# All column tiles of the first graph layer multiplied in fp32 with the tile stationary, in 18 tile slots

### Which function is being tuned?

```python
def gnn0(h, adj, W1, b1, W2, b2):
    h = (h @ W1.T + b1) @ W2.T + b2
    A = adj + eye(4096)
    r = rowsum(A) ** -0.5
    return (r[:, None] * A * r[None, :]) @ h

def gnn1(x, adj, W, b):
    d = where(rowsum(adj) > 0, rowsum(adj) ** -0.5, 0)
    return relu((d[:, None] * adj * d[None, :]) @ x @ W + b)

h = maximum(layernorm(x), 0);  x = x + gnn0(h, adj, ...)     # layer 0
h = maximum(layernorm(x), 0);  x = x + gnn1(h, adj, ...)     # layer 1
```

### What was edited?

All 28 column tiles are multiplied by `col`; `colT`, `hi`, `lo`, `uh`, `ul`, `s`, `sfold`, `sred` and `add1` are gone, with their buffers. The split parts of layer 1 (`ohi`, `olo`, `olov`) stay. GpSimd sums no tiles any more (12 before); VectorE sums 27 (17 before) and TensorE nine (seven before). There are 18 slots of 1 MB instead of 12; the low parts still lie over slots 0 to 12, and the layer 1 buffers Yparts and hi lie over the five further ones, so ScalarE waits for the last reader of those before it first writes there. Loads of tiles fall from 89 to 81 (64 first ones, and the repeats), and the eight groups are finished in another order. The copy `turned` goes from VectorE to ScalarE, and ten of the 16 low parts of layer 1 are now made by VectorE and six by GpSimd (six and ten before). All five order lists are new.

```diff
-SLOTS = 12
+SLOTS, MORE_SLOTS = 13, 5
...
-END_ORDER = (2, 5, 4, 6, 3, 1, 7, 0)
+END_ORDER = (6, 5, 3, 4, 2, 0, 1, 7)
...
 PE_ORDER = """
...
-col 1 1, hidden 6, col 0 1, turn 7, row 2 1, hidden 7, deg 2, row 3 0, row 3 1, col 2 2, row 3 2, ones 3 7
-colT 0 2, deg 3, col 1 2, row 4 0, row 4 1, colT 3 3, row 4 2, colT 0 3, row 4 3, row 5 0, colT 1 3, deg 4
...
+turn 0, ones 0 2, hidden 0, ones 0 3, ones 0 4, turn 1, ones 0 6, hidden 1, ones 0 7, turn 2, deg 0, turn 3
+hidden 2, ones 1 2, hidden 3, turn 4, row 1 0, col 0 0, hidden 4, ones 1 4, ones 1 7, turn 5, deg 1, row 2 0
+hidden 5, ones 2 3, col 1 1, turn 6, col 0 1, hidden 6, row 2 1, turn 7, deg 2, row 3 0, hidden 7, col 2 2
...
+row 7 6, col 3 6, deg 7, col 4 6, col 5 6, late 6, late 5, turn0 6, late 3, turn0 5, proj 6, turn0 3, late 4
...
+        folded = sb("folded", [P, GN])
         with ExitStack() as early:
-            sacc = sb("sacc", [P, OWN, GN], F32, early)
-            UH = sb("UH", [P, 2, 2, QB, HID], F32R, early)
-            folded = sb("folded", [P, GN], F32, early)
+            tiles = [sb(f"tiles{k}", [P, QB, GN], F32, early) for k in range(SLOTS)]
+            more_tiles = [sb(f"more_tiles{k}", [P, QB, GN], F32, early) for k in range(MORE_SLOTS)]
+        low = [sb(f"low{k}", [P, QB, GN], F32R) for k in range(SLOTS)]
         Yparts = sb("Yparts", [P, Y_RING, 2, QB, DF], F32R)
-        with ExitStack() as early:
-            tiles = sb("tiles", [P, SLOTS, QB, GN], F32, early)
-        low = sb("low", [P, SLOTS, QB, GN], F32R)
         hi = sb("hi", [P, HI_RING, 2, GN], F32R)
...
-        accT = sb("accT", [P, OWN, GN])
...
-                if kind == "lo":
-                    r, c, half = step[1:]
-                    tile, low_half = half_tile(last_stay(r, c)[0], half)
-                    pool.wait_ge(hi_ok, nth["hi", r, c, half])
-                    pool.wait_ge(s_ok, nth["s", r, c])
-                    nc.gpsimd.tensor_tensor(low_half, tile, hi[:, high_of(r, c, half)[0]].bitcast(F32), ALU.subtract
-                                            ).then_inc(lo_ok, 1)
...
-                if kind == "s":
...
-                    for b in range(0 if before else 1, QB):
-                        last = nc.vector.scalar_tensor_tensor(out=sacc[:, r], in0=tile[:, b], scalar=d0_of(c, b),
-                                                              in1=sacc[:, r], op0=ALU.mult, op1=ALU.add)
...
+            def more_slots_used():
+
+                act.wait_ge(unit_ps, more_units)
+                act.wait_ge(sum_ok, more_sums)
+
...
-                if kind == "hi":
...
+                if kind == "turned":
+                    i = END_OF[g]
+                    act.wait_ge(aggT_ps, i + 1)
...
+                    nc.scalar.activation(turned[:, i % 2], ps[:, BANK_T, :], ACT.Copy).then_inc(aggT_ok, 1)
...
-                if kind == "colT":
...
-                        for j in range(2):
-                            b = 2 * half + j
-                            nc.tensor.matmul(ps[:, bank, :], Uparts[:, 0, b], high[:, j], start=b == 0, stop=False)
-                            nc.tensor.matmul(ps[:, bank, :], Uparts[:, 1, b], high[:, j], start=False, stop=False)
-                            last = nc.tensor.matmul(ps[:, bank, :], Uparts[:, 0, b], low_half[:, j], start=False,
-                                                    stop=b == QB - 1)
...
-                if kind == "sfold":
...
```

More of the change, by code:

```diff
@@ L45 @@
 PE_ORDER = """
-ones 0 4, ones 0 5, turn 0, ones 0 7, hidden 0, turn 1, deg 0, turn 2, ones 1 2, ones 1 3, hidden 1, row 1 0
-turn 3, ones 1 5, hidden 2, hidden 3, turn 4, colT 0 0, hidden 4, row 2 0, turn 5, deg 1, hidden 5, turn 6
-col 1 1, hidden 6, col 0 1, turn 7, row 2 1, hidden 7, deg 2, row 3 0, row 3 1, col 2 2, row 3 2, ones 3 7
-colT 0 2, deg 3, col 1 2, row 4 0, row 4 1, colT 3 3, row 4 2, colT 0 3, row 4 3, row 5 0, colT 1 3, deg 4
-colT 2 3, row 5 1, col 4 4, row 5 2, col 0 4, row 5 3, row 5 4, colT 1 4, deg 5, colT 2 4, row 6 0, colT 3 4
@@ L51 @@
[L51 to L55, removed]
@@ L56 @@
-own 0
+turn 0, ones 0 2, hidden 0, ones 0 3, ones 0 4, turn 1, ones 0 6, hidden 1, ones 0 7, turn 2, deg 0, turn 3
+hidden 2, ones 1 2, hidden 3, turn 4, row 1 0, col 0 0, hidden 4, ones 1 4, ones 1 7, turn 5, deg 1, row 2 0
+hidden 5, ones 2 3, col 1 1, turn 6, col 0 1, hidden 6, row 2 1, turn 7, deg 2, row 3 0, hidden 7, col 2 2
+row 3 1, col 0 2, row 3 2, col 1 2, deg 3, row 4 0, row 4 1, col 3 3, row 4 2, col 0 3, row 4 3, col 1 3
+deg 4, col 2 3, row 5 0, col 4 4, row 5 1, col 0 4, row 5 2, col 1 4, row 5 3, col 2 4, row 5 4, col 3 4
@@ new lines @@
+deg 5, row 6 0, row 6 1, col 5 5, row 6 2, col 0 5, row 6 3, col 1 5, row 6 4, col 2 5, row 7 0, col 3 5
+row 6 5, col 4 5, deg 6, row 7 1, row 7 2, col 6 6, row 7 3, col 0 6, row 7 4, col 1 6, row 7 5, col 2 6
+row 7 6, col 3 6, deg 7, col 4 6, col 5 6, late 6, late 5, turn0 6, late 3, turn0 5, proj 6, turn0 3, late 4
+proj 5, late 2, turn0 4, proj 3, late 0, turn0 2, proj 4, late 1, turn0 0, proj 2, own 6, turn0 1, proj 0
+own 5, late 7, proj 1, turn0 7, own 3, proj 7, own 4, own 2, own 0, own 1, own 7
@@ L57 @@
 """
 DVE_ORDER = """
[L59 to L68, removed]
@@ L69 @@
-stats2 5, lateadd 3, turned 6, x1 4, ylow 2, turned 3, lateadd 1, x1 6, ylow 5, stats2 4, stats2 6, turned 1
-olov 4 1, x1 3, stats2 3, lateadd 7, ylow 4, x1 1, turned 7, ylow 6, lateadd 0, stats2 1, ylow 3, x1 7
-turned 0, stats2 7, olov 3 1, ylow 1, olov 1 0, olov 1 1, x1 0, stats2 0, olov 7 1, ylow 7, ylow 0
+stats 0, sum 0 0, sum 0 1, stats 1, ubias 0, sum 0 5, stats 2, fold 0, stats 3, ubias 1, sum 1 1, degA 0
+stats 4, d0 0, ubias 2, stats 5, scaleU 0, sum 1 3, d1 0, ubias 3, sum 1 5, stats 6, sum 1 6, add 0 0, ubias 4
@@ new lines @@
+fold 1, sum 2 2, degA 1, stats 7, d0 1, ubias 5, scaleU 1, d1 1, sum 2 4, sum 2 5, add 1 1, sum 2 6, add 0 1
+sum 2 7, ubias 6, fold 2, sum 3 3, degA 2, d0 2, scaleU 2, sum 3 4, d1 2, ubias 7, sum 3 5, add 2 2, sum 3 6
+add 0 2, sum 3 7, fold 3, add 1 2, sum 4 4, degA 3, d0 3, scaleU 3, sum 4 5, d1 3, add 3 3, sum 4 6, sum 4 7
+add 0 3, fold 4, sum 5 5, add 1 3, degA 4, d0 4, scaleU 4, add 2 3, d1 4, sum 5 6, add 4 4, sum 5 7, fold 5
+add 0 4, add 1 4, sum 6 6, add 2 4, sum 6 7, add 3 4, degA 5, fold 6, d0 5, scaleU 5, d1 5, add 5 5, sum 7 7
@@ new lines @@
+add 0 5, add 1 5, add 2 5, add 3 5, add 4 5, degA 6, fold 7, d0 6, scaleU 6, d1 6, add 6 6, add 0 6, add 1 6
+add 2 6, add 3 6, degA 7, d0 7, scaleU 7, add 4 6, d1 7, add 5 6, olov 6 0, olov 6 1, olov 5 0, lateadd 6
+olov 5 1, lateadd 5, lateadd 3, x1 6, stats2 6, lateadd 4, x1 5, stats2 5, lateadd 2, x1 3, stats2 3
+lateadd 0, x1 4, ylow 6, stats2 4, lateadd 1, x1 2, ylow 5, stats2 2, ylow 3, olov 3 0, olov 3 1, x1 0
+stats2 0, lateadd 7, ylow 4, olov 4 1, ylow 2, x1 1, stats2 1, x1 7, stats2 7, ylow 0, olov 0 0, olov 0 1
@@ L72 @@
+ylow 1, ylow 7, olov 7 1
 """
 ACT_ORDER = """
[L74 to L83, removed]
+relu0 0, turned0 0, relu0 1, turned0 1, relu0 2, relu0 3, turned0 2, acc 0, turned0 3, relu0 4, turned0 4
@@ new lines @@
+relu0 5, relu0 6, turned0 5, acc 1, relu0 7, turned0 6, turned0 7, acc 2, acc 3, acc 4, acc 5, acc 6, acc 7
+ohi 6 0, ohi 6 1, ohi 5 0, ohi 5 1, b2a 6, turned 6, b2a 5, turned 5, turned 3, b2a 3, relu 6, b2a 4, turned 4
+relu 5, yhi 6, turned 2, b2a 2, yhi 5, relu 3, b2a 0, turned 0, ohi 3 0, yhi 3, relu 4, ohi 3 1, b2a 1
+turned 1, ohi 4 0, yhi 4, ohi 4 1, relu 2, yhi 2, b2a 7, turned 7, ohi 2 0, ohi 2 1, relu 0, yhi 0, ohi 0 0
+relu 1, ohi 0 1, yhi 1, ohi 1 0, ohi 1 1, relu 7, ohi 7 0, yhi 7, ohi 7 1
@@ L84 @@
 """
 POOL_ORDER = """
[L86 to L95, removed]
+norm 0, norm 1, norm 2, norm 3, pow0 0, pow1 0, norm 4, loop 0, norm 5, norm 6, pow0 1, pow1 1, norm 7, loop 1
@@ L96 @@
+pow0 2, pow1 2, loop 2, pow0 3, pow1 3, loop 3, pow0 4, pow1 4, loop 4, pow0 5, pow1 5, loop 5, pow0 6, pow1 6
+loop 6, pow0 7, pow1 7, loop 7, ds 6, b2 6, ds 5, ds 3, b2 5, b2 3, norm2 6, ds 4, norm2 5, ds 2, b2 4
+norm2 3, ds 0, b2 2, norm2 4, ds 1, b2 0, b2 1, norm2 2, olo 4 0, ds 7, b2 7, norm2 0, olo 2 0, norm2 1
+olo 2 1, norm2 7, olo 1 0, olo 1 1, olo 7 0
 """
 LOAD_ORDER = """
-t 0 0 0, t 0 1 1, t 0 2 2, t 0 3 3, t 0 4 4, t 0 5 5, x 0, weights, x 1, t 0 6 6, x 2, t 0 7 7, x 3, t 1 1 5
-t 1 2 4, x 4, t 1 3 7, t 1 0 8, t 1 4 6, t 1 5 9, x 5, t 1 6 7, x 6, t 1 7 8, t 2 2 6, x 7, t 2 0 10, t 2 3 7
@@ L101 @@
[L101 to L105, removed]
@@ L106 @@
-t 4 7 7, t 3 7 4, t 7 2 9, t 1 7 6, t 7 5 2, t 7 7 10, t 7 4 1, t 0 7 11, t 7 6 0, t 7 3 5, t 7 1 3, t 7 0 7
-xa 6, xa 3, xa 1, xa 7, xa 0
+x 0, weights, t 0 0 13, t 0 1 12, t 0 2 11, t 0 3 10, x 1, t 0 4 9, t 0 5 8, x 2, t 0 6 7, x 3, t 0 7 0
+t 1 1 14, t 1 2 6, x 4, x 5, t 1 3 15, t 1 0 5, t 1 4 4, t 1 5 3, x 6, t 1 6 2, t 1 7 1, t 2 2 16, t 2 0 13
+x 7, t 2 3 5, t 2 4 1, t 2 5 0, t 2 1 13, t 2 6 17, t 2 7 2, t 3 3 14, t 3 0 12, t 3 4 17, t 3 1 13, t 3 5 2
```

(163 more changed lines are left out.)

### What did one profiled run look like?

How to read it: one execution, slowest core, us unless ns; L and a number is a source line. 1 busy time by engine, 2 the same in 40 slices (tenths; PEclk the granted TensorE clock), 3 DMA queues, 4 the chain that set the end, 5 groups by cost and what they waited for, 6 DMA issues and landing times.

```text
span 432.3 us, 7388 instructions; the slowest of 8 cores (422.2 to 432.3 us)
## 1 busy us (share of the span) xinstructions
PE 363.5 (84%) x2492; PEld 334.1 (77%) x2492; DVE 292.5 (68%) x444; ACT 127.9 (30%) x193; POOL 258.3 (60%) x162
## 2 busy tenths in 40 slices
PE   0096998969999976899698897999397999999985
PEld 0095998859999865699588786999277999888864
DVE  0236457576697999639845995199957479899923
ACT  0024353421204130104103120033140356758530
POOL 3727488783794645904761857248694355769640
PEclk9985699979999999699699899999888999999999
DMA  7989899999999977299879996999944622120001
GB/s 212 327 251 355 305 294 318 319 339 309 319 318 346 342 282 262 95 326 329 312 215 315 345 294 218 352 320 313 343 139 176 229 78 85 55 81 14 1 0 49
DMA packets 16596, 103.55 MB, mean 240 GB/s; under 512 B 1840, under 2 KB 2992, under 8 KB 5168
## 3 DMA queue, kind: packets, MB, share of 16 engines
q1 hardware_dynamic: 16560, 103.10, 71.6%
HBM read 102.56 MB, written 0.52 MB: 238 GB/s over the span
## 4 chain that ended last, share of the span: by engine, by line
PE 34%; DVE 26%; DMA 19%; issue 10%; POOL 4%; SPq 3%; ACT 2%; DVEq 1%; POOLq 0%; ACTq 0%
PE ps L787 18%; DMA tiles<-adj 17%; DVE sacc L578 13%; POOL low L462 3%; PE ps L921 2%; PE ps L876 2%; DMA tiles<-x 2%; PE ps L877 2%; PE ps L878 2%; PE ps L832 2%; DVE rsum L529 2%; SPq L386 1%; PE ps L937 1%; DVE stats L497 1%; PE ps L939 1%
## 5 line engine op out<-in xcount | busy, mean ns | idle before, releaser
L787 PE MATMUL ps<-U,tiles 128*128 128x130 f32 (+1 forms) x1472 | 173.5, 279 | 3.6 <-DVE U L564 1.5
L787 PEld LDWEIGHTS ps<-U,tiles 128*128 128x128 f32 x1472 | 171.7, 195 | 5.3 <-issue 4.3
L462 POOL TENSOR_TENSOR low<-tiles,hi 128x1024 fp32r<-128x1024 f32 x36 | 97.8, 2734 | 73.3 <-DVE sacc L578 73.3
L578 DVE SCALAR_TENSOR_TENSOR sacc<-tiles,U,sacc 128x512 f32<-128x512 f32 x67 | 90.5, 1354 | 14.1 <-DMA tiles<-adj 7.6
L724 ACT ACTIVATE hi<-tiles 128x1024 fp32r<-128x1024 f32 x36 | 36.8, 1052 | 72.1 <-DMA tiles<-adj 54.1
L876 PE MATMUL ps<-hi,UH 128*128 128x512 f32 x72 | 34.0, 473 | 26.0 <-POOL low L462 18.5
L787 PE MATMUL ps<-pick_one,tiles 128*128 128x2 f32 (+1 forms) x224 | 32.2, 292 | 24.6 <-DMA tiles<-adj 24.6
L787 PEld LDWEIGHTS ps<-pick_one,tiles 128*128 128x128 f32 x224 | 32.1, 233 | 24.9 <-issue 24.9
L876 PEld LDWEIGHTS ps<-hi,UH 128*128 128x128 f32 x72 | 15.2, 211 | 34.1 <-issue 31.9
L877 PE MATMUL ps<-hi,UH 128*128 128x512 f32 x72 | 31.0, 431 | 0.0
L878 PE MATMUL ps<-low,UH 128*128 128x512 f32 x72 | 30.7, 427 | 0.0
(11 more groups left out here) (79 smaller groups left out, 531.6 us busy)
## 6 DMA issues: line engine op xcount, KB each, us to landing
tiles<-adj SPq DMA_DIRECT2D x89, 1024.0 KB, 8.9
tiles<-x SPq DMA_DIRECT2D x8, 512.0 KB, 17.9
xs<-x SPq DMA_DIRECT2D x8, 512.0 KB, 3.6
out<-hY SPq DMA_DIRECT2D x4, 128.0 KB, 1.7
Wl1s<-Wl SPq DMA_DIRECT2D x1, 256.0 KB, 5.8
W1s<-W1t SPq DMA_DIRECT2D x1, 128.0 KB, 20.5
W2s<-W2t SPq DMA_DIRECT2D x1, 128.0 KB, 5.8
b2s<-b SPq DMA_DIRECT2D x1, 128.0 KB, 6.6
```

What stands on the lines that cost most here:

```text
L462: nc.gpsimd.tensor_tensor(low_half, tile, hi[:, high_of(r, c, half)[0]].bitcast(F32), ALU.subtract).then_inc(lo_ok, 1)
L578: last = nc.vector.scalar_tensor_tensor(out=sacc[:, r], in0=tile[:, b], scalar=d0_of(c, b), in1=sacc[:, r], op0=ALU.mult, op1=ALU.add)
L787: last = nc.tensor.matmul(ps[:, bank, b * UW + cols.start:b * UW + cols.stop], tile[:, j, at:at + P], operand(j), start=opens and b == 0 a ...
```

### How fast was the old version?

| what | value |
|---|---|
| time, median of 3 runs | 435.02 us (434.25 to 436.18) |
| the profiled execution: its own time | 433.87 us |
| its span on the slowest core (core 3) | 432.3 us |
| spans of the eight cores | 422.2 to 432.3 us |
| granted TensorE clock of core 3, mean | 0.937 |
| busy: TensorE | 363.5 us (84%) |
| busy: VectorE | 292.5 us (68%) |
| busy: GpSimd | 258.3 us (60%) |
| busy: ScalarE | 127.9 us (30%) |
| moved by DMA | 103.55 MB |
| moved from 100 to 150 us, DMA engines busy 0.98 | 325 GB/s |
| chain of work that ended last, shares by engine | PE 34%, DVE 26%, DMA 19%, issue 10%, POOL 4% |

### What was expected?

The prediction took TensorE to become the first stage's bound: 286 us of work, less 8 for the clock, plus 33 idle, gives 311 us; with a tail near 101 us, 412 us, 8 times in 10 between 397 and 428.

### Did it help?

Faster: a run takes 4.4% less time than it did.

The kernel after took 415.68 us in the median of 4 runs (413.72 to 418.62), the kernel before 434.63 us beside it (434.15 to 436.18). The ratio is 0.956, with a 95% interval of 0.950 to 0.963: 19 us, or 4.4%, faster.

The account below looks back on a forecast made before the run.

Parts of the forecast that it names:

- the waits from VectorE over GpSimd to TensorE and back to the slots: Until about 330 us: loads, scale products on VectorE, low parts on GpSimd, TensorE and slots wait in a chain; no engine full.
- the stage ahead of column 7: The part until about 330 us before the change; forecast to last 286 - 8 + 33 = 311 us after it.
- the tail: From 330 us on, TensorE works 96 of 102 us; forecast to stay near 101 us.
- The step that failed: the clock: In the first stage, a fuller TensorE holds its clock better than 0.92; 8 us counted back.
- 286 - 8: TensorE's work in the first stage: 268 us becomes 286 with the change, less 8 us for a better clock.
- two further tiles of row sums: In the first stage, two more tiles of ones on TensorE add about 9 us, at 32.2/7 us each.
- The term that hid it: idle time: First stage: of 62 us without TensorE work 33 stay, about 25 of the 62 lying before its first tile; 29 go.
- Loads pacing the first 100 us: At the kernel's start, loads still set the pace for the first 100 us.
- The loads saved: In the first stage, 8 MB fewer loads, some 26 us at 325 GB/s.
- The price of the fp32 form: On TensorE, a turned tile takes 2.85 us and an fp32 tile 3.50; 18 tiles add 12 us.
- The way to the other side: First stage keeps 62 us idle and clock 0.92 while TensorE gains work: about 450 us; slower was given 0.09.
- the 18 us: TensorE's added work in the first stage: 12 us fp32 tiles, about 9 tiles of ones, less about 3 for folds.

### Why was the prediction right, and where its sum was not?

**The main cause.** The kernel before was held back by VectorE's scale products on the 18 turned tiles. GpSimd made a tile's low part in place only after VectorE had read the tile, TensorE waited for the low part, and the slot came free after that. Leaving out only those products (and with them their share of the result), with the split and every turned multiply kept, took the kernel from 435.9 to 401.6 us. The fp32 form does the same sum as a 129th column on TensorE, and that alone, with slots, loads and sums as they were, took it from 435.8 to 411.9 us, a larger gain than that of the whole change (434.6 to 415.7). The rest of the change, taken together, cost about 4 us at the clock that it was granted.

The products were dear also because VectorE and GpSimd held each other up. The passes of the products took 0.75 us in the median but 1.35 us in the mean, and up to 2.69 us while GpSimd made a low part: 67 passes at 0.75 us would be 50 us by an estimate, and they took 90.5. GpSimd's low parts took 2.73 us in the median beside the products and 2.38 without them. No run here says how much of the time lost goes with this.

**What was right.** The prediction was 412 us, 397 to 428, and 415.7 was measured. It said that the waits from VectorE over GpSimd to TensorE and back to the slots set the time and that TensorE becomes the bound: the chain that ended last went from 34% to 80% TensorE. It put the stage ahead of column 7 at 311 us; it lasted 312.5. It put the tail, the part from column 7 on, at 101 us; it lasted 99.3. As 412 adds up parts of the span from the first to the last instruction, it is to be held against the span of the profiled run, 411.8 us; that run's own time was 413.7 us, and it was the fastest of the four.

**The step that failed: the clock.** The prediction counted 8 us back because a fuller TensorE would hold its clock better. It didn't: the granted clock of the slowest core was 0.937 before and 0.934 after, and from 20 to 60 us it fell from 0.74 to 0.62 while TensorE was busy in all of the 40 us. TensorE's work in the stage was 291 us and not 286 - 8 = 278. Those 13 us are the 8 that did not come back and 5 more, as two further tiles of row sums added 14 us (32.2 to 46.5) where 9 were counted. The cause is TensorE's row sums over two columns: seven tiles now instead of five, and four instead of two of them ahead of the first group's scale. With the same sums over 130 columns, the wide sums, the kernel after ran at 0.99 and took 399.7 us, 16 us less. The same edit gave the kernel before 3 us. So the low clock was nearly free before, and after it was the largest loss that any of these runs took away. Without the two further tiles the forecast of the clock had the right sign: with the split alone removed it was 0.94 in the stage instead of 0.92.

**The term that hid it: idle time.** 33 us of idle TensorE were expected to stay and 21.5 stayed. About 25 of the 33 were put before the first tile. The kernel before had 21.1 us there, and 3.5 us of the wait for loads came later; after, 17.2 us were left, as the first tile came at 19.2 us and a group's transposes ran ahead of it. Behind the first tile 8 us were expected and 4.3 stayed. That part goes with the slow clock, at which TensorE finds its loads there: with the wide sums it was 10 us. The two misses, 13 us too little work and 11.5 us too much idle, nearly cancel, so the good sum is not evidence for its terms.

**Loads pacing the first 100 us.** That held until the first tile at 19.2 us and was wrong behind it, as TensorE had no gap from 20 to 100 us. The loads ran at a DMA share of 1.01 until 60 us without holding it up, and from 60 to 100 us the share was 0.59: the queue of loads had stood from 47.4 to 75.5 us until ScalarE was done with an input of layer norm that lay in a slot (ScalarE itself had waited 13.3 us for TensorE there), and then it waited 17.8 us for TensorE to free slots. Only with wide sums, at a DMA share of 0.99 and a clock of 0.96, did loads hold TensorE up in that stretch, for a few us.

**The loads saved.** Eight tile loads fewer were counted among what frees the stage (26 us at 325 GB/s). They weren't needed: with all 89 loads and 12 slots but without the split the loads ran at 311 instead of 293 GB/s. What slots, loads, sums and orders bring together showed only at the high clock: with wide sums 408.8 us without them, 399.7 us with them. Which of them brings it is open.

**The price of the fp32 form.** The 0.65 us a tile, some 12 us in all, was somewhat low: the kernel that kept the turned multiplies and lost the products needed 352.3 us of TensorE and took 401.6 us, the one with fp32 tiles 367.8 us and 411.9 us. Their clocks were alike (0.952 and 0.950 on these cores). So the fp32 form cost 15 us of TensorE's work, and 10 of them showed in the time.

The way to the other side that the prediction named, 62 us of idle time kept and 450 us, did not come: its condition, the idle time, fell to a third. Its other half, a clock that stays at 0.92, did come, at 0.91. (Its sum takes off 3 us more without naming them; if they are those of the folds, the 18 us hold them already, and it would be 453.)

### What carries over to other kernels?

Ask of a helper's work who waits for it, not how busy it is: VectorE at 68% held back a TensorE at 84% because GpSimd, TensorE and the next load of the slot stood in line behind it, and moving its sum into a further column of a multiply paid for 15 us of dearer multiplies. Read the granted clock beside the busy time wherever the kind of multiply changes, and treat a stretch that is busy and at half clock as a loss to be priced. When a sum comes out right, hold its terms one by one against the new trace, as two errors may have cancelled.
